# Moving the sum of gated expert answers from a residual block into attention's last batch, and a semaphore clear with it

### What is the reference?

```python
# gated: the 3 chosen experts' softmax weights; router_out: all experts' answers
router_enc = jnp.einsum('btd,bte->btd', router_out, gated)
ffn = shared_enc + router_enc + x
...
xn = _layernorm(x, axis=-1)
x = x + _L0_attn_ref(xn, ...) + _L0_ffn_ref(xn, ...)
xn = _layernorm(x, axis=-1)
x = x + _L1_attn_ref(xn, ...) + _L1_ffn_ref(xn, ...)
```

### What was edited?

The first 7 batches' gated sums are done by VectorE at seven places within the last batch of attention, straight into `acc`, each behind its own semaphore for the gathers and behind the attention result of that batch. The gathers are issued as three batches, three batches, and two batches ahead of attention batches 4, 5 and 6, and none ahead of batch 7. The eighth batch's sum is done in `norm_and_mix`, between the statistics of batch 0 and those of batch 1. The tile `xs` is gone; statistics, normalized copies and the residual read `acc`. The semaphores of the first layer up to the routing are cleared by GpSimd behind attention batch 6, and the clear with its barrier behind attention is gone. The hardware loops of `norm_and_mix` are written out.

```diff
+GATED = (1, 3, 4, 6, 7, 8, 10)
+
+def add_experts(nc, R, b, steps):
+    K = R["aslot"].shape[1]
+    for k in range(K):
+        for t in range(b * T, (b + 1) * T):
+            rows = R["acc"][:, t]
+            last = nc.vector.scalar_tensor_tensor(out=rows, in0=R["got"][:, t * K + k], scalar=R["agate"][:, k, t:t + 1],
+                                                  in1=rows, op0=ALU.mult, op1=ALU.add)
+        steps.add(last)
+        steps.settle()
...
-        cleared, gathered = R["cleared"], sem("gathered")
+        cleared, gathered, gated = R["cleared"], [sem(f"gathered{n}") for n in range(B)], sem("gated")
...
-                each = NT // (2 * (hi - lo - 2)) if opens else B // (hi - lo)
+                each = NT // (2 * (hi - lo - 2)) if opens else -(-B // (hi - lo - 1))
                 for b in range(lo, hi):
                     if not opens:
-                        for n in range((b - lo) * each, (b - lo + 1) * each):
-                            gather_rows(nc, R, "a", R["aslot"], n, R["got"][:, n * T * K:(n + 1) * T * K], gathered, range(T * K))
+                        for n in range((b - lo) * each, min(B, (b - lo + 1) * each)):
+                            gather_rows(nc, R, "a", R["aslot"], n, R["got"][:, n * T * K:(n + 1) * T * K], gathered[n], range(T * K))
                     batch(b, b % 2)
...
+                    if b == hi - 2 and not opens:
+                        nc.gpsimd.sem_clear(range(min(R["past"]), max(R["past"]) + 1))
                 if opens:
                     pool.wait_ge(scattered, 16 * K * NT)
                 else:
-                    pool.wait_ge(gathered, 16 * K * NT)
+                    pool.wait_ge(gathered[B - 1], 16 * K * T)
...
                         if w % T == 1 and w > T:
                             normalize(b, u, w // T - 1, first)
+                        if not more and w in GATED:
+                            n = GATED.index(w)
+                            dve.wait_ge(gathered[n], 16 * R["aslot"].shape[1] * T)
+                            dve.wait_ge(added, n + 1)
+                            add_experts(nc, R, n, Chain(dve, gated, n * R["aslot"].shape[1]))
...
         part(HALF, B)
+        nc.prepend_free_semaphores(R["past"])
...
# norm_and_mix, VectorE: the looped batch with its add_experts is replaced by
+            def statistics(b):
+                for t in range(T):
+                    last = nc.vector.bn_stats(parts[:, t], R["acc"][:, b * T + t])
+                steps.add(last)
+            def spreads(u):
+                steps.settle()
+                for t in range(T):
+                    last = nc.vector.bn_aggr(moments[:, u, t], parts[:, t])
...
+            def outputs(b, u):
...
+            def add_normed(b, u):
...
+                nc.vector.tensor_tensor(rows, rows, xn_t[:, u], ALU.add).then_inc(summed, 1)
+            statistics(0)
+            spreads(0)
+            for b in range(len(GATED), B):
+                add_experts(nc, R, b, steps)
+            for b in range(B):
+                if b + 1 < B:
+                    statistics(b + 1)
+                outputs(b, b % 2)
+                if b + 1 < B:
+                    spreads((b + 1) % 2)
+                if b > 0:
+                    keep_logits(b - 1)
+                add_normed(b, b % 2)
...
# norm_and_mix, each of the five engines (PE and ACT: range(1, B // 2))
-            with sp.Fori(0, B // 2) as i:
+            for i in range(0, B // 2):
...
-    nc.clear_and_free_semaphores(nc.allocated_since(before))
-    nc.all_engine_barrier()
```

More of the change, by code:

```diff
@@ L2 @@
 from concourse import mybir
-from contextlib import ExitStack, contextmanager
+from contextlib import ExitStack
 F32 = mybir.dt.float32
@@ L1383, in norm_and_mix @@
         rstd = sb("rstd", [P, 2, 2, T])
-        xs = sb("xs", [P, 2, T, D])
         xn_t = sb("xn_t", [P, 2, T, D])
@@ L1388, in norm_and_mix @@
         hT_t = sb("hT_t", [P, 2, TAPS - 1 + L])
-        K = R["aslot"].shape[1]
-        got, taken = R["got"], sem("taken")
         xn_out, xT_out = [sem(f"xn_out{u}") for u in range(2)], [sem(f"xT_out{u}") for u in range(2)]
@@ L1438, in inverse_roots @@
                 nc.gpsimd.tensor_tensor(rstd[:, u], spread[:, u], minus_half[:], ALU.pow).then_inc(rstd_done, 1)
-            with pool.Fori(0, B // 2) as i:
+            for i in range(0, B // 2):
                 for u in range(2):
@@ L1450, in _ @@
             nc.vector.tensor_copy(rT[:], p_g[:].rearrange("p t e -> p (t e)")[:, 0:E]).then_inc(r_kept, 1)
[L1451 to L1464, removed]
+            steps = Chain(dve, chain)
             def keep_logits(b):
@@ L1468, in keep_logits @@
                 nc.vector.tensor_copy(R["logits2"][:, bass.ds(b * T, T), :], p_g[:]).then_inc(g_kept, 1)
[L1470 to L1476, removed]
+            def statistics(b):
                 for t in range(T):
-                    last = nc.vector.bn_stats(parts[:, t], xs[:, u, t])
+                    last = nc.vector.bn_stats(parts[:, t], R["acc"][:, b * T + t])
                 steps.add(last)
+            def spreads(u):
                 steps.settle()
-                if more:
-                    add_experts(*following, 0, steps, first and u == 0)
                 for t in range(T):
@@ L1486, in batch @@
                 steps.settle()
-                mean, var = moments[:, u, :, 0], moments[:, u, :, 1]
+                var = moments[:, u, :, 1]
                 steps.add(nc.vector.tensor_scalar(spread[:, u, 0], var, LN_EPS, None, ALU.add))
@@ L1491, in batch @@
                                                op0=ALU.mult, op1=ALU.add).then_inc(var_done, 1)
-                if more:
-                    for k in range(1, K - 1):
-                        add_experts(*following, k, steps)
+            def outputs(b, u):
                 dve.wait_ge(rstd_done, b + 1)
-                if not first:
-                    dve.wait_ge(xn_out[u], i * 16)
+                if b >= 2:
+                    dve.wait_ge(xn_out[u], (b // 2) * 16)
                     dve.wait_ge(x_turned, b - 1)
@@ L1501, in batch @@
                     for t in range(T):
-                        last = nc.vector.tensor_scalar(dst[:, u, t], xs[:, u, t], mean[:, t:t + 1], rstd[:, u, n, t:t + 1],
-                                                       ALU.subtract, ALU.mult)
+                        last = nc.vector.tensor_scalar(dst[:, u, t], R["acc"][:, b * T + t], moments[:, u, t, 0:1],
+                                                       rstd[:, u, n, t:t + 1], ALU.subtract, ALU.mult)
                     last.then_inc(done, 1)
-                if not (first and u == 0):
-                    keep_logits(b - 1)
[L1507 to L1524, removed]
+            def add_normed(b, u):
+                dve.wait_ge(xn_done, b + 1)
+                dve.wait_ge(h_ready, b + 1)
+                rows = R["acc"][:, b * T:(b + 1) * T]
+                nc.vector.tensor_tensor(rows, rows, xn_t[:, u], ALU.add).then_inc(summed, 1)
[10 more added lines that the diff above has]
+                if b > 0:
+                    keep_logits(b - 1)
+                add_normed(b, b % 2)
             keep_logits(B - 1)
@@ L1569, in _ @@
             batch(1, 1, False)
-            with pe.Fori(1, B // 2) as i:
+            for i in range(1, B // 2):
                 for u in range(2):
@@ L1596, in _ @@
                 batch(u, u, 0, True)
-            with act.Fori(1, B // 2) as i:
+            for i in range(1, B // 2):
                 for u in range(2):
@@ L2333, in two_layers @@
         carve("bw2", w1, w2, D)
-        with ExitStack() as first, signals_of_a_part(nc):
+        with ExitStack() as first:
             carve("xn", 0, NT * D, D)
@@ L2358, in two_layers @@
                     R["biases_in"], R["b2_zero"] = nc.alloc_semaphore("biases_in"), nc.alloc_semaphore("b2_zero")
+                    known = nc.snapshot_sems()
                     norm_and_project(nc, A, R)
@@ L2361, in two_layers @@
                     route(nc, R, "a", R["weights"][:], E0, K0, tiles0, logits=R["logits"][:], shared=shared)
+                R["past"] = nc.allocated_since(known)
                 attention(nc, A, R, lambda: expert_tiles(nc, R, "a", tiles0, E0, R["atable"], R["aanswers"], False))
```

### Where does the old version spend its time?

How to read it: one execution, slowest core, us unless ns; L and a number is a source line. 1 busy time by engine, 2 the same in 40 slices (tenths; PEclk the granted TensorE clock), 3 DMA queues, 4 the chain that set the end, 5 groups by cost and what they waited for, 6 DMA issues and landing times. The chain is left out here.

```text
span 1549.3 us, 22395 instructions
## 1 busy us (share of the span) xinstructions
PE 1219.1 (79%) x6563; PEld 657.6 (42%) x6564; DVE 1118.3 (72%) x1812; ACT 908.9 (59%) x1481; POOL 712.2 (46%) x634
## 2 busy tenths in 40 slices
PE   4769868888299988885399759886788887887886
PEld 3435412222099922211154339843444443444443
DVE  6767778888155488860573626568799999999995
ACT  4533157777188777776033214486777777777773
POOL 3221075651000051466110360066779788788883
PEclk9789989999699999999599989999799999999998
DMA  3548013442234321322111512210000000000001
GB/s 117 174 137 270 3 46 91 138 123 66 60 106 135 116 64 48 86 52 61 42 41 58 175 58 75 76 39 28 1 1 1 1 1 1 0 0 0 1 1 55
DMA packets 133760, 98.67 MB, mean 64 GB/s; under 512 B 27503, under 2 KB 119873, under 8 KB 133665
## 3 DMA queue, kind: packets, MB, share of 16 engines
q1 hardware_dynamic: 125473, 80.73, 17.8%
q0 software_dynamic: 8192, 16.79, 3.6%
HBM read 48.76 MB, written 40.24 MB: 57 GB/s over the span
## 5 line engine op out<-in xcount | busy, mean ns | idle before, releaser
L2086 DVE TENSOR_TENSOR_SCAN y_h<-y_p_da,y_dbu 128x512 f32<-128x512 f32 x256 | 297.7, 1206 | 28.7 <-ACT y_p_da L2037 14.3
L662 ACT ACTIVATE pr<-p_r 128x1024 f32<-128x1024 f32 x256 | 259.9, 1023 | 96.3 <-PE p_r L573 93.0
L684 DVE TENSOR_REDUCE nmax_sb<-p_r 128x2 f32<-128x1024 f32 x224 | 263.4, 1218 | 34.9 <-PE p_r L550 32.8
L1951 PE MATMUL y_p_y<-y_hc,ident_sb 128*128 128x512 f32 x512 | 247.6, 606 | 11.8 <-DVE y_yz L2110 11.3
L1881 POOL TENSOR_TENSOR y_dbu<-y_du,y_bs 128x512 f32<-128x512 f32 x192 | 239.6, 1272 | 31.1 <-ACT y_bs L2004 24.9
L2037 ACT ACTIVATE y_p_da<-y_dl,A_neg_sb 128x512 f32<-128x512 f32 x256 | 173.1, 688 | 73.0 <-DVE y_h L2086 70.2
L61 POOL DMA_INDIRECT hold_sb<-a_answers,aslot_sb x96 | 90.9, 947 | 160.2 <-POOLq L992 131.7
L583 PE MATMUL p_o<-pr,va 128*32 128x512 f32 x1024 | 138.1, 612 | 17.5 <-ACT pr L662 9.0
L1871 POOL TENSOR_TENSOR y_hc<-y_h,y_cs 128x512 f32<-128x512 f32 x96 | 126.8, 1342 | 50.9 <-ACT y_cs L2028 49.9
L1951 PEld LDWEIGHTS y_p_y<-y_hc,ident_sb 128*128 128x128 f32 x512 | 96.0, 194 | 91.6 <-issue 71.7
L550 PE MATMUL p_r<-ks_sb,qs_sb 48*128 48x512 bf16 x448 | 88.7, 392 | 34.3 <-ACT pr L662 26.3
(11 more groups left out here) (288 smaller groups left out, 2280.5 us busy)
## 6 DMA issues: line engine op xcount, KB each, us to landing
a_table<-zeros_sb SPq DMA_DIRECT2D x1, 7168.0 KB, 32.6
axs<-a_table SPq DMA_DIRECT2D x28, 256.0 KB, 2.9
a_answers<-ay SPq DMA_DIRECT2D x28, 256.0 KB, 2.2
hold_sb<-in_L_ffn_gate_up_proj SPq DMA_DIRECT2D x1, 4096.0 KB, 14.0
q_parts<-qk_p SPq DMA_DIRECT2D x8, 384.0 KB, 2.6
k_parts<-qk_p SPq DMA_DIRECT2D x8, 384.0 KB, 3.3
qs_sb<-q_parts SPq DMA_DIRECT2D x32, 96.0 KB
ks_sb<-k_parts SPq DMA_DIRECT2D x32, 96.0 KB
```

Source lines behind the costliest of these rows:

```text
L662: nc.scalar.activation(pr[:, w % 2, 2 * x:2 * x + 2], p_r[:, bank("st", 2 * w + x)], ACT.Exp).then_inc(exp_done, 1)
L684: nc.vector.tensor_reduce(nmax[:, t, h:h + HQ + 1:HQ], p_r[:, bank("max", p)], AX.X, ALU.max, negate=True).then_inc(max_done, 1)
L1951: nc.tensor.matmul(p_y[:, c], R["ident"][:], hc[:, n % 4, c], start=n == 0, stop=n == NS - 1).then_inc(y_sum, 1)
L2086: nc.vector.tensor_tensor_scan(h[:, n % 4, c], p_da[:, c], dbu[:, n % 2, c], 0.0, ALU.mult, ALU.add).then_inc(h_done, 1)
```

### How fast was the old version?

| what | value |
|---|---|
| median of 3 runs | 1550.97 us (1550.91 to 1555.17) |
| profiled execution, its own time | 1551.02 us |
| span of the profile | 1549.3 us |
| busy: PE / DVE / ACT / POOL | 1219.1 / 1118.3 / 908.9 / 712.2 us |
| mean granted TensorE clock | 0.929 |

### Faster or slower?

Run time stayed within half a per cent, down by 0.4%.

The changed kernel took 1546.38 us (median of 8 runs, 1544.89 to 1548.7) against 1551.2 us before. The quotient of these two medians is 0.9969; the ratio on record, taken of the fast runs with a 95% interval, is 0.996, 0.9951 to 0.9969, and in a second set of runs 0.9967, 0.9958 to 0.9976. It is faster by 0.3 to 0.4%.

A forecast was written before the change was run, and what follows sets the result against it. TensorE was taken to bound norm_and_mix's steady state, so only its first transpose's start counts: 1551.0 - 1.1 (clear and barrier) - 1.9 (VectorE's work ahead) = 1548.0 us, range 1540.0 to 1550.3.

The forecast's parts named there:

- The estimate of 9.6 us for the new chain: VectorE's work ahead of norm_and_mix's first normalized copy: 9.6 us instead of 11.5 us, so 1.9 us go.
- the rival on the slower side: Attention's last batch: additions' waits hold back VectorE's normalizing and TensorE by some 10 us, giving 1558 us; slower 0.06.
- the other case: Attention's last batch: the clear makes GpSimd drain already behind batch 6, some 8 us more go, about 1540 us; one in five.

### Why was the prediction right in direction and range, and too small?

The forecast was a gain of 3.0 us, 1.1 from the clear and 1.9 from VectorE's work ahead of the first transpose, with 62% on "within 0.3%". Measured were 4.8 and 4.9 us in two sets (ratios 0.996, 0.9951 to 0.9969, and 0.9967, 0.9958 to 0.9976). The class given 62% was missed and the one given 32% came (faster), if narrowly, as the second interval reaches into the other; the time lay in the range.

**Main cause: the stages behind attention start earlier.** From attention's last matmul to the end of norm_and_mix's last one, the kernel before takes 126.0 us and the changed one 122.1 us, in two traces each. With nothing changed but 13 spare additions that put the first transpose back to 34.6 us behind attention (34.0 before, 30.7 after the change), the time was 1552.0 us, ratio 0.9995 to the kernel before (0.9986 to 1.0004). The earlier start carries the gain. Of the 3.9 us, about 1.1 us are the clear's, 2.2 us those of VectorE's shorter chain ahead of the first transpose, and 0.5 us those of the written-out loops.

Step by step:

- *TensorE bounds the steady state, so additions taken from VectorE there gain nothing.* This held. With the sums put back into every batch, but the loops written out and the clear moved as in the change, a steady batch took 10.92 us, as in the changed kernel.
- *The clear and its barrier are worth 1.1 us.* This held in the stretch: put back alone, the first transpose came 31.8 us behind attention in place of 30.7 us.
- *VectorE's work ahead of the first transpose shrinks by 1.9 us.* It shrank by 2.2 us (11.5 to 9.3 us), and with the sums alone put back the first transpose came 2.1 us later. The estimate of 9.6 us for the new chain was 0.3 us too long.
- *Nothing else on the path changes.* This step failed: the written-out loops were put at nothing in the sum. TensorE's transposes of batches 1 and 7 stand at 777.82 and 843.83 us before, at 776.13 and 841.65 us after, so six batches take 66.01 and 65.52 us, 0.5 us less. In the kernel before itself, batch 1, which is written out for TensorE and ScalarE there too, took 10.92 us and the looped ones 11.00 or 11.03 us. The rows show where, TensorE's wait for ScalarE's copy (before, then after):

```profile
790.19 1.06 PE L1552 MATMUL m_p_g<-m_rT,m_xT_t 128*128 128x16 f32 x8 [0.41 <-ACT m_xT_t L1583]
```

```profile
788.39 1.06 PE L1554 MATMUL m_p_g<-m_rT,m_xT_t 128*128 128x16 f32 x8 [0.30 <-ACT m_xT_t L1585]
```

- *The additions in attention's last batch do not delay it.* This held: 186.0 and 185.9 us for attention's second part, though VectorE's work in the last batch rose from 2.74 to 23.45 us. The normalizing step that was held back most came 1.0 us later than before and the next one on time, against some 10 us in the rival on the slower side. In three further traces with these additions (clear put back, 4 and 13 spare additions) the part took 186.5 to 186.7 us; in two of them its last matmuls ran at half clock.
- *GpSimd's 9.07 us drain stays, with one chance in five that the clear makes it drain early, for about 1540 us.* It stayed: the clear alone took 0.31 us and drained nothing. The price of the other case was right. With a drain written behind the clear the one at attention's end took 1.22 us, and the kernel 1540.13 us, ratio 0.9917 (0.9901 to 0.9932).
- *Everything behind simply shifts.* This failed in the parts, and that it held in the sum is luck. The stages from norm_and_mix's end to the state space took 239.0 us in place of 235.4 us, and the state space 445.2 us in place of 448.9 us, with unchanged instructions; together 684.2 and 684.3 us. TensorE's granted clock was 0.53 and not 1.00 from 855 to 862 us, behind small transposes with gaps, and 0.97 and not 0.91 from 1110 to 1165 us, early in the state space. Nothing in the forecast makes the two cancel, and they need not: with the clear alone put back, the first part took 238.9 us and the state space 448.8 us, 687.7 us together. A shift of the start is enough to move the stretches at half clock, as the 13 spare additions alone brought 234.9 and 449.1 us back. It does not settle them alone: with the sums put back norm_and_mix ended 123.2 us behind attention, as with the clear put back, and the two parts took 235.1 and 449.3 us. What else decides where the clock falls, no run here shows. (The Trainium skill, "TensorE: Matmul & The Clock Gate", section "What's actually happening", says that the low clock is the default and activity releases it; the traces agree: in the changed kernel's, the granted clock was 0.50 from 736 to 751 us, in which TensorE ran nothing, and 0.99 from 770 to 775 us, in its matmuls of batch 0.)

Three things stay open. The traces' 3.9 us are within the interval of the second set of runs (3.7 to 6.5 us, the ratio's interval times the median before) and below that of the first (4.8 to 7.6 us); by the medians about 1 us has no row. And the clear put back alone cost 4.1 us in time (1551.67 against 1547.59 us), though 1.1 us in the stretch: its state space ran at a lower clock (0.91 from 1110 to 1165 us, 0.97 in the changed kernel), and what brought that about was not found. By the time, then, that kernel can't be told from the one before (ratio 0.9991, 0.9982 to 1.0001), so shares of the gain by part hold for the stretch up to norm_and_mix's end and not for the time. And a delay of 1.5 us by 4 spare additions cost 2.0 us, so time does not follow the start one for one.

### What carries over to other kernels?

When an engine bounds a stage from its second batch on, work taken off another engine pays only ahead of that stage's first instruction: count the chain up to that instruction, and besides it only the waits that the bounding engine still has inside a batch (here for ScalarE's copy, 0.41 us in a loop and 0.30 us written out). Look on that chain for sequencer rows that no busy share shows; here a drain behind 96 indirect DMAs cost 8 us, nearly four times the 2.2 us that moving the sums gained there, and one more drain placed where GpSimd was idle hid it (1540.13 us in place of 1547.59 us). For gains of a few us, test with a pure delay that gives the start back: if the time returns, the gain is the start, and what unchanged stages behind it win or lose with the clock is not put down to the lines that were changed.

### What did the runs show of the hardware?

The drain's cost follows the indirect DMAs issued since the last one: 9.07 us behind 96 gathers (1.1 us of it a running addition), 2.67 us behind 32 in a later block with nothing running, 5.07 us behind the 32 after those (2.3 us of it a running operation), 0.04 us behind none, and 1.22 us where the gathers had been drained 28 us earlier. It does not go away with time: in attention's first part the drain took 9.6 us though the last of its 96 scatters was issued 58 us ahead of it.

A shift of 0.07 us at the start made an operation of 0.17 us take 3.88 us. In the first trace of the changed kernel VectorE's small operation took 3.88 us beside GpSimd's fill of 3.50 us, and ended with it; in the second trace the fill began a little later, and the same operation took 0.17 us. It took 3.85 to 3.88 us in three of the nine traces and 0.17 to 0.22 us in the other six. VectorE and GpSimd, first trace, then second:

```profile
5.77 3.88 DVE L233 TENSOR_SCALAR stat<-stat 128x4 f32<-128x4 f32 x1
```

```profile
6.13 3.50 POOL L213 MEMSET ks_sb<- 128x4096 f32 x1
```

```profile
5.78 0.17 DVE L233 TENSOR_SCALAR stat<-stat 128x4 f32<-128x4 f32 x1
```

```profile
6.20 3.50 POOL L213 MEMSET ks_sb<- 128x4096 f32 x1
```

The first attention matmul then came at 207.20 and 205.39 us. How much of that is this wait's is not shown: over all traces it came at 207.2 to 208.3 us in the three with the long operation and at 205.4 to 207.3 us in the six without. The Trainium skill, "SBUF — State Buffer", section "Who interferes with whom", says that such an operation can need a port pair shared with GpSimd and then waits for the other's whole instruction. The trace agrees: the operation took 3.88 us and ended with the fill, at 9.65 and 9.63 us.
